# Two small attentions with the division by the softmax sums moved behind the value products

## What was changed

In both small attentions the exponentials are no longer normalized: they are transposed and multiplied by the values as they are. Beside each value product stands a second one with blocks of ones (`ones_v`, 32 columns, set once by GpSimd), which puts the sum of each head into the same layout as its attended values. ScalarE copies both halves from PSUM into free columns of `probs`; GpSimd raises the sums to the power -1 (128 columns in the first attention, 256 in the second) and multiplies. The output projection waits for that. The value biases, added by ScalarE in that copy before, are now added by VectorE when the values are spread, from two small extra loads. `middle` stays for the two large attentions only; ScalarE's four short exponentials per unit and the negated maxima go; GpSimd shifts all 16 heads. The new helper `scores_read(engine, u)` waits for the transposes of unit u in a small attention and for its normalization in a large one.

```diff
@@ -544,19 +553,23 @@
                 for q in range(NQ // 2, NQ, 2):
                     down(q)
 
-            def project(layer, q, w, aokeys):
+            def project(layer, q, w, divided):
                 ps, filled = take_narrow(("proj", layer, q))
-                for key in aokeys:
-                    pe.wait_ge(*narrow.empty(key))
+                pe.wait_ge(attended_ready, divided)
                 for c in range(NC):
                     m = mm(ps[:, 0:D], qT[:, c, qoff(q)], w[:, c, :], start=c == 0, stop=c == NC - 1)
                 m.then_inc(filled, 1)
 
             def turn_probs(u):
                 ps, filled = take_wide(("T", u), among=TURNS)
-                pe.wait_ge(prob_ready, probcount[u + 1])
+                if u >= base["3"] or u < base["2a"]:
+                    pe.wait_ge(exp_done, shiftcount[u + 1])
+                    src = scoresb[:, u % 3, :]
+                else:
+                    pe.wait_ge(prob_ready, probcount[u + 1])
+                    src = probs[:, u % 2, :]
                 for j in range(8):
-                    m = nc.tensor.transpose(ps[:, j * P:(j + 1) * P], probs[:, u % 2, j * P:(j + 1) * P], ident[:])
+                    m = nc.tensor.transpose(ps[:, j * P:(j + 1) * P], src[:, j * P:(j + 1) * P], ident[:])
                 m.then_inc(filled, 1)
...
@@ -785,9 +798,14 @@
                 pe.wait_ge(*wide.empty(("T", u)))
                 if i == 0:
                     pe.wait_ge(vpad_ready, 16)
+                    pe.wait_ge(ones_ready, 8)
                 for j in (0, 2, 4, 6, 1, 3, 5, 7):
                     po = 32 * (j // 2)
-                    m = mm(ps[po:po + 32, 0:P], vpad1[:, q // 2, 8 * c + j, :], probsT[:, u % 2, j * P:(j + 1) * P],
+                    mm(ps[po:po + 32, 0:P], vpad1[:, q // 2, 8 * c + j, :], probsT[:, u % 2, j * P:(j + 1) * P],
+                       start=j % 2 == 0, stop=j % 2 == 1)
+                for j in (0, 2, 4, 6, 1, 3, 5, 7):
+                    po = 32 * (j // 2)
+                    m = mm(ps[po:po + 32, P:2 * P], ones_v[:, j % 2, :], probsT[:, u % 2, j * P:(j + 1) * P],
                            start=j % 2 == 0, stop=j % 2 == 1)
...
@@ -927,13 +945,17 @@
 
             def values3(q):
                 u = base["3"] + q
-                ps, filled = take_narrow(("ao", 3, q), 2)
+                ps, filled = take_narrow(("ao", 3, q))
                 pe.wait_ge(*wide.empty(("T", u)))
                 if q == 0:
                     pe.wait_ge(vpad_ready, 24)
                 for c in range(NC):
                     for j in range(4):
-                        m = mm(ps[32 * j:32 * j + 32, c * P:(c + 1) * P], vpad3[:, q // 2, 4 * c + j, :],
+                        mm(ps[32 * j:32 * j + 32, c * P:(c + 1) * P], vpad3[:, q // 2, 4 * c + j, :],
+                           probsT[:, u % 2, (4 * c + j) * P:(4 * c + j + 1) * P], start=True, stop=True)
+                for c in range(NC):
+                    for j in range(4):
+                        m = mm(ps[32 * j:32 * j + 32, D + c * P:D + (c + 1) * P], ones_v[:, 2, :],
                                probsT[:, u % 2, (4 * c + j) * P:(4 * c + j + 1) * P], start=True, stop=True)
...
@@ -1218,13 +1242,8 @@
                                          ACT.Exp, scale=1.0 / 16).then_inc(quarter.drained[quarter.slot(key)], 1)
 
             def exp(u):
-                act.wait_ge(max_ready, u + 1)
-                for h in range(DIRECT):
-                    nc.scalar.activation(scoresb[:, u % 3, h * T:(h + 1) * T], scoresb[:, u % 3, h * T:(h + 1) * T],
-                                         ACT.Exp, bias=negmx[:, u % 3, h:h + 1], accum_out=sums[:, u % 3, h:h + 1])
                 act.wait_ge(shifted, shiftcount[u + 1])
-                nc.scalar.activation(scoresb[:, u % 3, DIRECT * T:], scoresb[:, u % 3, DIRECT * T:], ACT.Exp
-                                     ).then_inc(exp_done, 1)
+                nc.scalar.activation(scoresb[:, u % 3, :], scoresb[:, u % 3, :], ACT.Exp).then_inc(exp_done, 1)
 
...
@@ -1241,10 +1260,12 @@
                 nc.scalar.activation(scoresb[:, u % 3, DIRECT2 * T:], scoresb[:, u % 3, DIRECT2 * T:], ACT.Exp
                                      ).then_inc(exp_done, 1)
 
-            def attended(layer, q, c, vb):
-                key = ("ao", layer, q, c)
+            def attended(key, n, u, width):
+
                 act.wait_ge(*narrow.full(key))
-                evac(qT[:, c, qoff(q)], narrow_ps[:, narrow.slot(key), 0:P], narrow, key, bias=column(vb, c))
+                if n >= 2:
+                    act.wait_ge(attended_ready, n - 1)
+                evac(probs[:, u % 2, 512:512 + 2 * width], narrow_ps[:, narrow.slot(key), 0:2 * width], narrow, key)
 
...
@@ -1465,21 +1482,19 @@
 
                 key = ("S", u)
                 dve.wait_ge(*wide.full(key))
-                if u >= 2:
-                    dve.wait_ge(prob_ready, probcount[u - 2])
+                scores_read(dve, u - 3)
                 s3 = scoresb[:, u % 3, :].rearrange("p (h k) -> p h k", h=16)
                 v.scalar_tensor_tensor(out=s3, in0=wide_ps[:, wide.slot(key), :].rearrange("p (h k) -> p h k", h=16),
                                        scalar=scale, in1=addend, op0=ALU.mult, op1=ALU.add
                                        ).then_inc(wide.drained[wide.slot(key)], 1)
                 dve.wait_ge(*wide.empty(key))
-                link(v.tensor_reduce(mx[:, u % 3, :], s3, AX, ALU.max))
-                v.tensor_scalar(negmx[:, u % 3, 0:DIRECT], mx[:, u % 3, 0:DIRECT], -1.0, None, ALU.mult).then_inc(max_ready, 1)
+                v.tensor_reduce(mx[:, u % 3, :], s3, AX, ALU.max).then_inc(max_ready, 1)
 
             def front2(u):
 
                 key = ("S", u)
                 dve.wait_ge(*wide.full(key))
-                dve.wait_ge(prob_ready, probcount[u - 2])
+                scores_read(dve, u - 3)
                 s3 = scoresb[:, u % 3, DIRECT2 * T:].rearrange("p (h k) -> p h k", k=T)
...
@@ -1765,14 +1771,11 @@
             def shift(u):
                 pool.wait_ge(max_ready, u + 1)
                 s3 = scoresb[:, u % 3, :].rearrange("p (h k) -> p h k", h=16)
-                g.tensor_tensor(s3[:, DIRECT:], s3[:, DIRECT:],
-                                mx[:, u % 3, DIRECT:].unsqueeze(2).broadcast_to([P, 16 - DIRECT, T]), ALU.subtract
+                g.tensor_tensor(s3, s3, mx[:, u % 3, :].unsqueeze(2).broadcast_to([P, 16, T]), ALU.subtract
                                 ).then_inc(shifted, 1)
 
             def normalize(u):
-                if u in LATE:
-                    return
-                pool.wait_ge(rcp_ready, u + 1)
+                pool.wait_ge(rcp_ready, probcount[u + 1])
                 if u >= 2:
...
@@ -1873,10 +1882,28 @@
                 multiply_wq(n)
             pool.wait_ge(*wide.full(("x1T", 1)))
 
+            def divide(n, u, dst, key, width):
+
+                pool.wait_ge(*narrow.empty(key))
+                num, den = (probs[:, u % 2, 512 + o:512 + o + width] for o in (0, width))
+                link(g.tensor_tensor(den, den, mone[:].broadcast_to([P, width]), ALU.pow))
+                g.tensor_tensor(dst, num.rearrange("p (c n) -> p c n", n=P), den.rearrange("p (c n) -> p c n", n=P), ALU.mult
+                                ).then_inc(attended_ready, 1)
+
+            def divide1(step):
+                if 0 <= step - 2 < len(units1):
+                    q, c = units1[step - 2]
+                    divide(step - 2, base["1"] + step - 2, qT[:, c:c + 1, qoff(q)], ("ao", 1, q, c), P)
+
+            def divide3(step):
+                if 0 <= step - 2 < NQ:
+                    q = step - 2
+                    divide(len(units1) + q, base["3"] + q, qT[:, :, qoff(q)], ("ao", 3, q), D)
+
             def attend(first, n, k, done, name, each=None, shifts=True):
                 for step in range(-2, n + 4):
-                    if 0 <= step + (not shifts) < n:
-                        normalize(first + step + (not shifts))
+                    if not shifts and 0 <= step + 1 < n:
+                        normalize(first + step + 1)
                     if shifts and step + 2 < n:
...
@@ -1884,6 +1911,7 @@
                     stream_norm(k, done(step), done(step - 1), name)
 
             def rows_between1(step):
+                divide1(step)
                 if 0 <= step < 2 * NQ and step % 2 == 0:
```

More of the change, by code:

```diff
@@ L22 @@
 GROUP = 4
-DIRECT = 4
 DIRECT2 = 8
@@ L42 @@
     ("L0_q_b", 2), ("L0_k_b", 2), ("L0_postnorm_w", 2), ("L0_mlp_b1", 8),
-    ("L1_bq", 2), ("L1_bk", 2), ("L1_bv", 2),
+    ("L1_bq", 2), ("L1_bk", 2),
     ("L2_bq1", 16), ("L2_bk1", 16), ("L2_bv1", 16),
@@ L48 @@
     ("L2_b_fc1", 8),
-    ("L3_ln1_w", 2), ("L3_ln1_b", 2), ("L3_q_b", 2), ("L3_k_b", 2), ("L3_v_b", 2),
+    ("L3_ln1_w", 2), ("L3_ln1_b", 2), ("L3_q_b", 2), ("L3_k_b", 2),
     ("L3_ln2_w", 2), ("L3_ln2_b", 2), ("L3_fc_b", 8),
@@ L122, in build @@
         one = sb("one", [P, 1])
+        mone = sb("mone", [P, 1])
```

(73 more changed lines are left out.)

## What the kernel has to compute

```python
# block 1: 32 query heads of 8, 8 key heads
q = hidden @ Wq + bq; k = enc @ Wk + bk; v = enc @ Wv + bv
scores = einsum('bkgld,bksd->bkgls', q, k) / sqrt(8) + mask
attn = softmax(scores, axis=-1)
out = einsum('bkgls,bksd->bkgld', attn, v) @ Wo + bo
x = layer_norm(out + hidden) * gamma + beta
# block 3: 16 heads of 16, mask by where()
x = layer_norm(hidden); q, k, v as above
scores = where(mask, einsum('bhqd,bhkd->bhqk', q, k) / sqrt(16), lowest)
out = einsum('bhqk,bhkd->bhqd', softmax(scores), v) @ cproj_w + cproj_b
hidden = out + hidden; hidden + mlp(layer_norm(hidden))
```

## Baseline

| what | us |
|---|---|
| median of the runs | 749.85 |
| span of the profiled execution | 747.7 |
| TensorE / VectorE / ScalarE / GpSimd busy in the span | 671.5 / 488.0 / 362.8 / 311.6 |
| first small attention, 266 to 282 us: TensorE, VectorE, ScalarE, GpSimd busy | 13.80, 15.52, 12.45, 14.64 |
| second small attention: starts of two fronts, two units apart | 658.33 and 668.41 |
| its end, 678 to 688 us: TensorE, VectorE, ScalarE, GpSimd busy | 8.95, 8.06, 5.59, 3.57 |

### Profiler output for the unedited kernel

One profiled execution on the slowest core, in us unless ns is written; L12 is line 12 of the kernel. 1 busy time (PEld: TensorE's weight loads), 2 busy tenths in 40 slices (PEclk: granted clock), 3 DMA queues, 4 the chain that ended last, 5 costly groups with the idle time before them and its releaser, 6 DMA issues.

```text
span 747.7 us, 11666 instructions
## 1 busy us (share of the span) xinstructions
PE 671.5 (90%) x4260; PEld 478.9 (64%) x4260; DVE 488.0 (65%) x848; ACT 362.8 (49%) x963; POOL 311.6 (42%) x306
## 2 busy tenths in 40 slices
PE   8689999898996887799999999999987998786898
PEld 7465655467983554577746877765676995354688
DVE  4455668647359999756565765527588773698543
ACT  2144445438324777456565536648641322585311
POOL 5033274534027899275044655005257132583100
PEclk9888999999999999899999999999998998998899
DMA  7966655000033000062510002230000003000000
GB/s 217 246 170 174 163 154 136 2 30 1 1 119 106 2 1 1 3 225 88 166 57 1 2 0 85 86 113 0 1 0 1 1 2 112 1 1 0 1 29 29
DMA packets 41010, 47.24 MB, mean 63 GB/s; under 512 B 5793, under 2 KB 35066, under 8 KB 40954
## 3 DMA queue, kind: packets, MB, share of 16 engines
q1 hardware_dynamic: 39784, 45.47, 20.4%
q10 hardware_dynamic: 1170, 1.02, 0.6%
HBM read 38.24 MB, written 8.13 MB: 62 GB/s over the span
## 4 chain that ended last, share of the span: by engine, by line
PE 63%; DVE 25%; ACT 4%; issue 3%; POOL 3%; DMA 1%; ACTq 0%; SPq 0%; POOLq 0%; DVEq 0%
PE narrow_ps L528 9%; PE wide_ps L509 8%; PE wide_ps L878 7%; PE narrow_ps L900 6%; PE wide_ps L820 5%; PE narrow_ps L709 5%; PE wide_ps L861 4%; DVE mx L1475 3%; DVE scoresb L1471 3%; PE wide_ps L559 3%; PE wide_ps L848 3%; DVE sums L1495 2%; DVE mx L1557 2%; PE wide_ps L645 2%; DVE region L1630 2%
## 5 line engine op out<-in xcount | busy, mean ns | idle before, releaser
L1755 POOL TENSOR_TENSOR rstd<-veps,mhalf 128x1 f32<-128x1 f32 x56 | 33.1, 591 | 166.1 <-DVE veps L1399 160.0
L1779 POOL TENSOR_TENSOR probs<-scoresb,rcp 128x1024 f32<-128x1024 f32 x36 | 70.1, 1948 | 27.9 <-DVE rcp L1500 27.9
L1098 ACT ACTIVATE probsT<-wide_ps 128x1024 f32<-128x1024 f32 x40 | 41.1, 1026 | 65.9 <-PE wide_ps L559 65.9
L509 PE MATMUL wide_ps<-xq_r,wstream_r 128*128 128x512 f32 x192 | 64.9, 422 | 8.4 <-issue 8.0
L528 PE MATMUL narrow_ps<-wstream_r,hidden 128*128 128x256 f32 x576 | 70.9, 284 | 0.3 <-DVE xB L1427 0.3
L528 PEld LDWEIGHTS narrow_ps<-wstream_r,hidden 128*128 128x128 f32 x576 | 70.4, 192 | 1.1 <-DVE xB L1427 0.5
L559 PEld LDWEIGHTS wide_ps<-ident,probs 128*128 128x128 f32 x320 | 38.7, 148 | 44.9 <-issue 44.5
L559 PE MATMUL wide_ps<-ident,probs 128*128 128x128 f32 x320 | 45.4, 289 | 23.4 <-POOL probs L1779 19.2
L1557 DVE TENSOR_REDUCE mx<-wide_ps 128x2 f32<-128x640 f32 x64 | 49.4, 817 | 22.1 <-PE wide_ps L645 22.1
L820 PE MATMUL wide_ps<-scoresb_r,probs_r 128*128 128x256 f32 x256 | 54.3, 295 | 6.5 <-DVE wstream_r L1611 4.2
L878 PE MATMUL wide_ps<-region,actT 128*128 128x512 f32 x128 | 57.3, 595 | 1.4 <-ACT scoresb L1237 1.4
(11 more groups left out here) (196 smaller groups left out, 1576.5 us busy)
## 6 DMA issues: line engine op xcount, KB each, us to landing
wstream<-in_L_xattn_wk SPq DMA_DIRECT2D x8, 512.0 KB, 4.0
wstream<-in_L_xattn_wv SPq DMA_DIRECT2D x8, 512.0 KB, 4.9
wstream<-in_L_xattn_wo SPq DMA_DIRECT2D x8, 512.0 KB, 4.0
qrow<-qscratch SPq DMA_DIRECT2D x16, 192.0 KB
xq<-in_wqT SPq DMA_DIRECT2D x6, 512.0 KB, 5.2
kscratch<-kparts SPq DMA_DIRECT2D x8, 320.0 KB, 2.4
qscratch<-qparts SPq DMA_DIRECT2D x8, 256.0 KB, 2.8
wstream<-in_L_xattn_mlp_w SPq DMA_DIRECT2D x4, 512.0 KB, 4.2
```

What stands on the lines that cost most here:

```text
L509: m = mm(ps[:, j * 512:(j + 1) * 512], w1[pw][:, kc, f * P:(f + 1) * P], xparts[px][:, kc, half * 512:(half + 1) * 512], start=kc == 0 and ...
L1098: nc.scalar.activation(dst, src, ACT.Identity, **kw).then_inc(ring.drained[ring.slot(key)], 1)
L1779: g.tensor_tensor(probs[:, u % 2, :].rearrange("p (h k) -> p h k", h=16), s3, rcp[:, u % 3, :].unsqueeze(2).broadcast_to([P, 16, T]), ALU. ...
```

## A guess before measuring

GpSimd was to set the pace: 0.6 us more a unit, times 16, 10 us in the first small attention; 7.5 us against 5.0, times 8, 20 us in the second; tails zero. That gave 780 us; predicted 778, range 743 to 850.

## Timing with the edit

Slower: a run takes 83.1% more time than it did.

The changed kernel takes 1369.03 us (median of 4 runs, 1366.84 to 1369.95) against 748.31 us before (4 runs of the same comparison): a ratio of 1.831, 95% interval 1.824 to 1.838. The profiled execution's span is 1368.3 us against 747.7 us.

The account below looks back on a forecast made before the run.

Parts of the forecast that it names:

- the term for the power: GpSimd's inversion of the sums in both small attentions: 12 ns a column guessed, 1.9 us a unit in the first, 3.4 in the second.
- the forecast's other terms: GpSimd's work per unit of the first small attention besides the power: 1.9 us shift, then 0.5, 0.3 and 0.4 us.
- the forecast's own sum of 780 us: Whole kernel: 10 us more in the first small attention, 20 us more in the second, zero for the tails.
- GpSimd becomes the engine that sets the pace: Both small attentions: GpSimd takes 5.0 us a unit in the first, 7.5 us in the second, against 5.0 there before.
- VectorE gets lighter: First small attention: sum, reciprocal and negated maximum leave VectorE, about 1.1 us a unit, and the two late multiplications.
- The way to the other side: Rival: power costs hardly more than an addition, TensorE sets about 4.3 us a unit, about 744 us; no chance of its own.
- the tails: Late multiplications and sums leave both tails, copy, power and multiplication enter; counted as zero, but shortening in the cheap-power case.
- the products with ones: TensorE in the first small attention: they repeat the value products, 0.64 us, bringing it to about 4.4 us a unit.

## Afterwards

### Why the prediction had the right direction and the wrong size

**The main cause.** GpSimd's power costs 160 ns a column: 20.7 us over the 128 columns of each unit of the first small attention, 41.2 us over the 256 of the second, 661 us in the kernel, of which some 627 us lengthen it (the difference of the spans with the power and with a multiplication in its place). With a multiplication in the place of the power, over the same columns with the same operand, the kernel took 742.8 us instead of 1369.0 us. With the inversion by VectorE's reciprocal it took 745.3 us. These two runs show the cause; one run with the power over half of the columns (1051.1 us; 10.54 us over 64 columns, 20.74 us over 128) shows that its price grows in proportion to the columns, and one with the power in the first attention only (1052.1 us) that each attention pays about half.

**The step that failed** is the term for the power. The forecast bounded a column between 1.5 ns, as in an addition, and 200 ns, if nothing overlaps, and took 12 ns. The trace shows 160 ns, thirteen times as much. The page before held the evidence. A power over one column took 591 ns, an addition or subtraction of no columns some 380 ns by the line through 256 and 768 columns, and the difference of about 200 ns was written down as the upper bound. The price came out near it. (Not on it: the straight line through 128 and 256 columns gives 0.47 us for one column, where the row has 0.59 us, with another exponent, -0.5.) No row told that the time of one column of a power would overlap that of the next. The forecast guessed so and put the range's top at 850 us, though at its own bound of 200 ns a column, 16 x 128 + 8 x 256 = 4096 columns make 819 us more. The direction hung on the same guess: with the forecast's other terms, 3.1 us and 0.38 us for the power's fixed part, GpSimd stays under the 4.38 us of a unit as long as a column costs less than about 7 ns, an estimate. The 778 us stated are 2 us under the forecast's own sum of 780 us, and no term accounts for them.

**GpSimd becomes the engine that sets the pace: right.** The forecast had 5.0 us a unit in the first attention; it was 23.7 us, all of it on GpSimd, which was busy 328.15 of 334 us:

```profile
233.00:567.00 334.00, 74.85 (x689) 47.95 (x688) 57.64 (x66) 36.69 (x47) 328.15 (x57) 0.62 0.00 0
```

(The columns of this view by stretch: length, then busy us of TensorE, its weight loads, VectorE, ScalarE and GpSimd, the granted clock, the DMA share, GB/s.) In the second attention one power follows the other at 1267.42 - 1224.27 = 43.15 us, against 7.5 us forecast:

```profile
1224.27 41.16 POOL probs L1889
1265.43 0.07 issue
1265.50 0.72 POOL xq L1890
1266.22 0.51 POOL rstd L1761
1266.73 0.69 POOL xB L1757
1267.42 41.16 POOL probs L1889
```

The other terms of that sum held: shift 1.9 us, multiplication 0.46 and 0.72 us, row addition 0.7 us (once in two units in the first attention).

**VectorE gets lighter: right, and worth nothing behind the power.** It lost the sums, reciprocals and negated maxima; its busy time fell from 488.0 to 464.7 us. But its normalizations of the token rows (`xn`) waited 391.8 us in all for GpSimd's inverse deviations, which stand behind the powers in GpSimd's order.

**The way to the other side: the size came out, the way to it did not.** If the power cost hardly more than an addition, the forecast said, TensorE would set 4.3 us a unit, the tails would shorten, and the time would be about 744 us. The kernel with a multiplication in its place took 742.8 us, but no sum led to the 744, and that they agree is in part luck. In the steady part two units took 9.40 us, longer than the 8.89 us before. (The forecast's 4.38 us a unit was read over seven units, in which short ones of 4.0 us and long ones of 4.9 us alternate, four and three of them; over pairs it is 4.44 us.) The round goes over four stations: front on VectorE, shift and division on GpSimd, projection, scores and transposes on TensorE, back to the front. TensorE was busy 41.57 of the 48 us from 250 to 298 us, up from 40.00: 4.07 us a unit instead of 3.70, so the products with ones brought 0.37 us and not 0.64, as they overlap the value products in part.

The gain lies where the pipeline fills. Here are the fronts of the two attentions, before (L1471) and with the multiplication (L1487): their number, the shortest, median and longest in ns, and the starts of the first and the last.

```profile
L1471 DVE SCALAR_TENSOR_TENSOR scoresb<-wide_ps,mask x16: 1159/1161/1226, 230.4 to 293.6; 128x1024 f32<-128x1024 f32 x16
...
L1471 DVE SCALAR_TENSOR_TENSOR scoresb<-wide_ps,mask x8: 1160/1161/1225, 639.8 to 668.4; 128x1024 f32<-128x1024 f32 x8
...
L1487 DVE SCALAR_TENSOR_TENSOR scoresb<-wide_ps,mask x16: 1214/1225/1225, 232.2 to 293.0; 128x1024 f32<-128x1024 f32 x16
...
L1487 DVE SCALAR_TENSOR_TENSOR scoresb<-wide_ps,mask x8: 1215/1224/1225, 637.8 to 662.3; 128x1024 f32<-128x1024 f32 x8
```

From first to last front an attention went from 63.2 to 60.8 us and from 28.6 to 24.5 us. The first four fronts start 2.4 us apart instead of 2.6 to 3.8, since VectorE no longer sums and inverts between them; from the first to the fifth that is 10.1 us instead of 14.9 in the first attention and instead of 14.7 in the second. The slower steady part takes about half of it back in the first attention. Its draining, from the start of the last front to the first product of the next block's heads, shrank only from 17.5 to 16.7 us. Up to the split of the last MLP's input the kernel was 7.1 us ahead (693.64 against 686.54 us). So the lighter VectorE was worth something once the power was gone. These are readings of the two traces; no run took the sums off VectorE alone.

**TensorE's clock is a consequence, not a cause.** While TensorE waited, the granted clock fell to 0.62 of full speed in the mean of the stretch above (1.2 GHz is 0.5). The projection of a unit in the second attention took 2.04 us, against 1.10 us for the same four matmuls in the first attention of the kernel with the multiplication at full clock. It is a few microseconds beside 41.2 us of power, and the chain from one power to the next does not hold TensorE at all.

The Trainium skill, page "GPSIMD Engine Reference", section "4.1 Engine selection", sends elementwise additions, multiplications and maxima on a tile to VectorE and calls GpSimd about two times slower for operations with two inputs. In the kernel before, the multiplication of 1024 columns by the inverted sums took 1.95 us on GpSimd and 1.23 us on VectorE, 1.6 times as long. The inversion of 128 columns is 22 times slower there: 20.74 us by power against 0.95 us by VectorE's reciprocal. The direction agrees in both, the factor roughly for the multiplication and not for the power.

### What to carry to other kernels

An operation that is cheap on one column says nothing about a tile until its price for each column is known: subtract the fixed part, multiply what is left by the columns, and take overlap between columns as something to be shown. Here the power on one column was affordable (0.59 us, 56 times) and on 128 columns ruinous, while the same place, with a reciprocal on VectorE, cost 0.95 us. When work leaves the engine that sets the pace, price what is put in its stead before counting what is taken away.

### What the runs showed of the hardware that was not expected

- GpSimd's power takes 160 ns a column of 128 partitions: 10.54, 20.74 and 41.17 us over 64, 128 and 256 columns, a straight line with 0.31 us at its foot. It makes no difference whether the exponents are a repeated column or a full tile (20.74 and 20.80 us; with the tile the kernel took 1368.6 us in one run). The durations hardly differ from unit to unit: 20.72 to 20.78 us for the sixteen over 128 columns, 41.13 to 41.19 us for the eight over 256. All of these had the exponent -1 and 128 partitions; why the power is dear, and what another exponent or fewer partitions cost at this width, no run shows.
- The same instruction form with a multiplication takes 0.41 us over 128 columns and 0.75 us over 256, so 2.6 ns a column. The Trainium skill, page "GPSIMD Engine Reference", section "3.1 Elementwise — side-by-side cycle accounting", counts about 2.6 cycles an element at 1.2 GHz for an addition of two inputs, an estimate of 2.2 ns. The traces here agree for multiplications of two full tiles in the kernel before, 0.80 us over 256 and 2.44 us over 1024 columns, so 2.1 ns a column. The subtraction of the maxima, with an operand that repeats over 64 columns, goes at 1.45 ns (1.53 us over 768, before, and 1.91 us over 1024). The power is some 60 times the multiplication.
- VectorE's reciprocal costs 0.95 us over 128 and 1.75 us over 256 columns, 6.3 ns a column.
- The granted clock of TensorE is lower in the slices of the page where TensorE had little to do: 9 tenths in most slices in which it was busy 9 tenths, 5 to 7 tenths in the two attentions, where it was busy 0 to 3 tenths.
